# Loading only the distinct rows of the first contexts and of Wk, and filling the upper partitions on chip

## The edit

`cT[0]` and `wk` are each loaded in two transfers: partitions 0 to 63 whole, and partitions 64 to 127 of chunk 0 alone. ScalarE rounds the contexts of n = 0 in two pieces, and Wk by chunks instead of by halves of the heads, the last chunk on the lower 64 partitions alone. GpSimd makes the upper half of `c_h` from the lower partitions, and VectorE copies the lower rows of Wk, with a cast, into the upper half of `wk_h`. The low part of Wk is made in two pieces, by chunk, instead of four, and TensorE waits for all of it before the first half of the keys. `cT[1]` is loaded and rounded as before.

```diff
@@ loads (SyncE)
-            sp.dma_start(m.cT[:, 0, :, :], cT[0]).then_inc(s.cT_loaded[0], 16)
-            sp.dma_start(m.wk[:, :, :], wk).then_inc(s.wk_loaded, 16)
+            sp.dma_start(m.cT[0:SLOT, 0, :, :], cT[0, 0:SLOT]).then_inc(s.cT_loaded[0], 16)
+            sp.dma_start(m.cT[SLOT:128, 0, 0, :], cT[0, SLOT:128, 0, :]).then_inc(s.cT_loaded[0], 16)
+            sp.dma_start(m.wk[0:SLOT, :, :], wk[0:SLOT]).then_inc(s.wk_loaded, 16)
+            sp.dma_start(m.wk[SLOT:128, 0, :], wk[SLOT:128, 0, :]).then_inc(s.wk_loaded, 16)
@@ split_context (GpSimd)
-                pool.wait_ge(s.c_rounded, n + 1)
+                pool.wait_ge(s.c_rounded, 2 * n + 1)
...
-                g.tensor_tensor(upper, m.cT[SLOT:128, n, NC - 1, :], upper, ALU.subtract).then_inc(s.c_split, 1)
+                if n == 0:
+                    pool.wait_ge(s.c_rounded, 2)
+                    g.tensor_tensor(upper, m.cT[0:SLOT, 0, NC - 1, :], m.c_h[0:SLOT, 0, NC - 1, :], ALU.subtract
+                                    ).then_inc(s.c_split, 1)
+                else:
+                    g.tensor_tensor(upper, m.cT[SLOT:128, n, NC - 1, :], upper, ALU.subtract).then_inc(s.c_split, 1)
@@ TensorE, b == 0
                     pe.wait_ge(s.wk_split, 2)
+                    pe.wait_ge(s.wk_repeated, 1)
                     project_keys(0, 0, m.t_bank[0])
-                    pe.wait_ge(s.wk_split, 4)
                     project_keys(0, 1, m.t_bank[1])
@@ round_context (ScalarE)
-                act.wait_ge(s.cT_loaded[n], 16)
-                copy(m.c_h[:, n, :, :], m.cT[:, n, :, :], s.c_rounded)
+                if n == 0:
+                    act.wait_ge(s.cT_loaded[0], 32)
+                    copy(m.c_h[:, 0, 0, :], m.cT[:, 0, 0, :], s.c_rounded)
+                    copy(m.c_h[0:SLOT, 0, 1, :], m.cT[0:SLOT, 0, 1, :], s.c_rounded)
+                else:
+                    act.wait_ge(s.cT_loaded[n], 16)
+                    copy(m.c_h[:, n, :, :], m.cT[:, n, :, :], s.c_rounded)
@@ rounding of Wk (ScalarE)
-            act.wait_ge(s.wk_loaded, 16)
-            for half in range(2):
-                heads = slice(4 * half, 4 * (half + 1))
-                copy(m.wk_h[:, :, heads, 0:D],
-                     m.wk[:, :, :].rearrange("p k (h d) -> p k h d", h=HEADS)[:, :, heads, :], s.wk_rounded)
+            act.wait_ge(s.wk_loaded, 32)
+            for k, rows in ((0, slice(0, 128)), (1, slice(0, SLOT))):
+                copy(m.wk_h[rows, k, :, 0:D], by_head(m.wk[rows, k, :]), s.wk_rounded)
@@ low parts of Wk (VectorE)
-            def low_key_weights(half):
-                dve.wait_ge(s.wk_rounded, half + 1)
-                heads = slice(4 * half, 4 * (half + 1))
-                for k, rows in ((0, slice(0, 128)), (1, slice(0, SLOT))):
-                    v.scalar_tensor_tensor(m.wk_l[rows, k, heads, 0:D], by_head(m.wk[rows, k, :])[:, heads, :], 1.0,
-                                           m.wk_h[rows, k, heads, 0:D], ALU.mult, ALU.subtract).then_inc(s.wk_split, 1)
+            def repeat_key_weights():
+                dve.wait_ge(s.wk_loaded, 32)
+                v.tensor_copy(m.wk_h[SLOT:128, 1, :, 0:D], by_head(m.wk[0:SLOT, 1, :])).then_inc(s.wk_repeated, 1)
+
+            def low_key_weights(k):
+                dve.wait_ge(s.wk_rounded, k + 1)
+                rows = slice(0, 128 if k == 0 else SLOT)
+                v.scalar_tensor_tensor(m.wk_l[rows, k, :, 0:D], by_head(m.wk[rows, k, :]), 1.0,
+                                       m.wk_h[rows, k, :, 0:D], ALU.mult, ALU.subtract).then_inc(s.wk_split, 1)
...
             query_residue(1)
+            repeat_key_weights()
             low_key_weights(0)
             low_key_weights(1)
```

More of the change, by code:

```diff
@@ L215, in semaphores @@
     s.wk_split = sem("wk_split")
+    s.wk_repeated = sem("wk_repeated")
     s.wv_split = sem("wv_split")
```

## The computation

```python
# x: (32, 128, 320), ctx: (32, 128, 192); 8 heads of 40; the last 4 rows of ctx are special
enc, ca = ctx[:, :124], ctx[:, 124:]
hs = mha(x @ Wq, enc @ Wk, enc @ Wv)
ca_q1 = einsum('btc,th->bch', ca, Wq_ca)[:, indices]        # 128 rows
ca_hs1 = mha(ca_q1, x, x)
ca_hs2 = mha(ca_hs1 @ Wq, ca @ Wk_ca, ca @ Wv_ca)
out = (hs + ca_hs2) @ Wout + b_out + x
```

## Baseline

| | |
|---|---|
| time, median of 2 runs | 71.96 us (71.85 to 72.06) |
| profiled execution, its own time | 72.52 us |
| its span, slowest core (all cores) | 70.7 us (69.2 to 70.7) |
| TensorE busy | 63.5 us, 90% |
| VectorE busy | 50.8 us, 72% |
| ScalarE busy | 40.5 us, 57% |
| GpSimd busy | 29.4 us, 41% |
| granted TensorE clock, slowest core | 0.976 |
| read from memory, per core | 5.89 MB |
| chain that ended last | PE 69%, DVE 13%, DMA 7% |

### One profiled run, no edit

The page is one execution under the profiler, slowest core; times in us unless marked ns, Lnnn a source line. Parts: engine busy times, 40 slices in busy tenths (PEclk is TensorE's granted clock), DMA queues, the critical chain, the costliest instruction groups (busy, mean ns, idle before and its releaser), DMA issues.

```text
span 70.7 us, 1786 instructions; the slowest of 8 cores (69.2 to 70.7 us)
## 1 busy us (share of the span) xinstructions
PE 63.5 (90%) x647; PEld 53.9 (76%) x647; DVE 50.8 (72%) x141; ACT 40.5 (57%) x96; POOL 29.4 (41%) x50
## 2 busy tenths in 40 slices
PE   4983899869999999999999999999999998995940
PEld 3661577569899998989788997978997996993720
DVE  3070885999669549059989536999957899799950
ACT  5431319676143997984399944359981478823100
POOL 5996641700040481697550693462183485000000
PEclk9999658999999999999999999999999999999999
DMA  0978899999996000014640020000002000000013
GB/s 0 257 103 244 229 260 222 225 315 269 340 358 233 13 0 0 9 41 145 165 118 0 9 77 15 0 5 0 9 0 93 0 0 0 9 0 0 0 64 121
DMA packets 4544, 6.98 MB, mean 99 GB/s; under 512 B 840, under 2 KB 2952, under 8 KB 4536
## 3 DMA queue, kind: packets, MB, share of 16 engines
q1 hardware_dynamic: 4536, 6.87, 34.7%
HBM read 5.89 MB, written 0.98 MB: 97 GB/s over the span
## 4 chain that ended last, share of the span: by engine, by line
PE 69%; DVE 13%; DMA 7%; issue 4%; ACT 2%; SPq 1%
DMA wq<-in_wq 7%; PE s_bank L678 6%; PE t_bank L687 5%; PE r L505 5%; PE b_bank L648 4%; PE b_bank L601 4%; PE a_bank L703 4%; PE a_bank L590 4%; PE b_bank L656 4%; PE s_bank L499 3%; PE r L577 3%; PE r L506 3%; DVE maxA L1093 2%; PE r L508 2%; DVE shift L1126 2%
## 5 line engine op out<-in xcount | busy, mean ns | idle before, releaser
L461 POOL TENSOR_TENSOR p_lo<-pA,p_hi 124x512 f16<-124x512 f32 x6 | 7.2, 1206 | 8.5 <-ACT p_hi L899 7.9
L499 PE MATMUL s_bank<-warm 128*128 128x256 bf16 x35 | 7.0, 372 | 1.0 <-DVE warm L1016 1.0
L443 POOL TENSOR_TENSOR v_res<-v_nat,v_hi 124x320 f32<-124x320 f32 x4 | 3.1, 767 | 10.6 <-ACT v_nat L836 10.6
L891 ACT ACTIVATE pB<-t_bank 128x512 f32<-128x512 f32 x8 | 4.3, 596 | 4.1 <-PE t_bank L635 4.1
L499 PEld LDWEIGHTS s_bank<-warm 128*128 128x128 bf16 x35 | 4.3, 135 | 2.8 <-DVE warm L1016 1.0
L1093 DVE TENSOR_REDUCE maxB<-s_bank 128x4 f32<-128x512 f32 x8 | 5.3, 677 | 1.4 <-PE s_bank L617 1.3
L1093 DVE TENSOR_REDUCE maxA<-s_bank 128x4 f32<-128x496 f32 x8 | 5.3, 666 | 0.7 <-PE s_bank L678 0.7
L678 PE MATMUL s_bank<-kT,qT 64*128 64x124 f32 x64 | 5.7, 284 | 0.0
L1126 DVE TENSOR_TENSOR shift<-s_bank,maxA 128x496 f32<-128x496 f32 x8 | 5.4, 671 | 0.0
L687 PE MATMUL t_bank<-ident,shift 128*124 128x128 f32 x32 | 5.0, 278 | 0.3 <-DVE shift L1126 0.3
L678 PEld LDWEIGHTS s_bank<-kT,qT 64*128 64x128 f32 x64 | 4.8, 187 | 0.3 <-issue 0.2
(11 more groups left out here) (194 smaller groups left out, 211.4 us busy)
## 6 DMA issues: line engine op xcount, KB each, us to landing
x<-in_x SPq DMA_DIRECT2D x4, 256.0 KB, 9.9
xT<-in_xT SPq DMA_DIRECT2D x4, 192.0 KB, 6.6
out<-y SPq DMA_DIRECT2D x4, 160.0 KB, 1.8
cT<-in_cT SPq DMA_DIRECT2D x2, 256.0 KB, 7.8
wqT<-in_wqT SPq DMA_DIRECT2D x1, 512.0 KB, 8.0
wout<-in_wout SPq DMA_DIRECT2D x1, 480.0 KB, 9.6
vw<-vw_parts SPq DMA_DIRECT2D x3, 160.0 KB, 3.1
wq<-in_wq SPq DMA_DIRECT2D x2, 176.0 KB, 3.8
```

The costliest lines, as they stand in the source:

```text
L461: g.tensor_tensor(m.p_lo[0:SE, u, :, :], m.pA[0:SE, u, :, :], m.p_hi[0:SE, u, :, :], ALU.subtract).then_inc(s.p_split, 1)
L499: mm(m.s_bank[0][:, 0:WARM_COLS], m.warm[:, :], m.warm[:, 0:1].to_broadcast([128, WARM_COLS]), start=True, stop=True)
L891: nc.scalar.activation(m.pB[:, u, :, :], blocks(m.t_bank[u], S, PAIRS), ACT.Exp).then_inc(s.expB_made, 1)
```

## Expected

The prediction took TensorE to bound the kernel from the first key projection on, released by VectorE; 0.7 - 0.3 = 0.4 us later, less if early loads land sooner, gave 72.2 us, between 71.6 and 72.8 us.

## Timing with the edit

The kernel now needs 0.6% more time.

The changed kernel takes 72.35 us (median of 34 runs, 71.91 to 73.18) against 71.92 us before (median of 33). The ratio is 1.006, with a 95% interval of 1.0042 to 1.0079: 0.43 us slower, clear of noise and well within 2%.

A forecast was written before the change was run, and what follows sets the result against it.

The forecast's parts named there:

- the start of the first key projection sets the end: Chain of waits: nearly everything after 14.74 us is TensorE back to back, so that start sets the kernel's end.
- the cast costs 0.3 us and the low parts 0.44 us each: VectorE ahead of the first keys: TensorE waits 1.18 us behind `c_res` instead of 0.48, 0.7 us later.
- GpSimd is released 0.3 us earlier: After the first half of the contexts' rounding GpSimd starts some 0.3 us earlier; slow `c_res` on VectorE gains 0.3 us back.
- 144 KB less to load are worth nothing there: Early load queue: about 0.6 us fewer transfers, counted as nothing because only some cores wait and VectorE was still behind.
- The sum: Start of the keys: 0.7 us later less 0.3 us back, 0.4 us later in all, less if early loads land sooner.
- loads that land sooner: Early loads: the shorter queue may let them land sooner, making the loss less than 0.4 us; no separate size given.

## Afterwards

### Why the prediction was right, and where its steps were off

The prediction was 72.2 us with a range of 71.6 to 72.8; the kernel takes 72.35 us against 71.92 before, ratio 1.006. The main cause of the loss is work of VectorE in front of the first key projection: a new cast of 64x320, and a first key matmul that waits for both low parts of Wk whole instead of for half of the heads. Just ahead of that projection VectorE works through `m_st`, a piece that has nothing to do with Wk, then the residue `c_res`, then Wk. From the end of `m_st` to the first key matmul it took 1.92 us before and takes 2.36 us now, 0.44 us more, and the time grew by 0.43 us. The last column of the table is a core's span, in the mean of the eight cores and of all executions that the ratio rests on, against the kernel before.

| kernel | m_st to keys, us, mean of 8 cores, one profile | against before | ratio of times (95%) | mean span against before, us |
|---|---|---|---|---|
| before | 1.92 | | 1 | |
| contexts' part alone | 1.53 | -0.39 | 0.9963 (0.9931 to 0.9996) | -0.29 |
| Wk part alone | 2.60 | +0.68 | 1.0135 (1.0088 to 1.0181) | +0.71 |
| the change | 2.36 | +0.44 | 1.006 (1.0042 to 1.0079) | +0.44 to +0.52 |
| the change, TensorE waiting for half of the heads | 1.94 | +0.02 | 1.0013 (0.9983 to 1.0043) | +0.10 |
| the change, Wk whole from memory, no cast | 1.89 | -0.03 | 0.9987 (0.9953 to 1.002) | +0.01 |
| before, with a cast that nothing reads | 2.28 | +0.36 | 1.007 (1.0025 to 1.0114) | +0.37 |
| the change, with the loads of before | 2.56 | +0.64 | 1.0082 (1.0039 to 1.0125) | +0.61 |

The two measures agree within 0.1 us for every kernel, so what lies ahead of `m_st` has no larger part in the effect.

Step by step:

- The step that the start of the first key projection sets the end: right. From that matmul to the end of the span it is 55.9 to 56.1 us on all eight cores of both profiles. Its reason, that nearly all of the chain behind it is TensorE back to back, was too strong: on the slowest core before, TensorE had 44.0 us of those 56 and VectorE 7.4 us, nearly all of it after 56 us. None of that is touched by the change.
- The step that the cast costs 0.3 us and the low parts 0.44 us each, so that TensorE waits 1.18 us behind `c_res` instead of 0.48, 0.7 us later: right in the durations, 0.32 and 0.89 us where nothing runs beside them. The delay was a little under-counted: between instructions and up to the first matmul some 0.03 to 0.1 us are lost. From the end of `c_res` to the keys it was 0.56 and 0.57 us on cores 2 and 3 before, where GpSimd was out of the way by then, and is 1.36 us on core 5 now: 0.8 us, not 0.7. In the mean of the cores, with the part of the change that concerns Wk alone, the keys came 0.68 us later.
- The cast is shown to be a cost by itself: added to the kernel before, with nothing reading it, it cost 0.36 us in the trace and 0.7% of the time (ratio 1.007). The waiting for both low parts is shown too: with the low part in four pieces again, and the first half of the keys released after two, the kernel took 72.02 us against 72.01 before (ratio 1.0013). Without the cast, with Wk loaded whole, it took 71.77 us (ratio 0.9987). Either of the two put back brings the loss to about nothing, because the contexts' part gains about as much as one of them costs.
- The step that GpSimd is released 0.3 us earlier and gives VectorE 0.3 us back in `c_res`: about right in size, wrong in place on most cores. The contexts' part alone (the first contexts loaded, rounded and split as changed, Wk as before) made the kernel faster, 71.76 us against 72.01, and brought the keys 0.39 us nearer; added to the part that concerns Wk, it was worth 0.24 us (2.60 us from `m_st` to the keys without it, 2.36 us with it). But the prediction read the place from the slowest core, where GpSimd's last piece lay beside `c_res`. On six of the eight cores it lay beside Wk's first low part, whose four pieces took 1.20 to 1.56 us instead of 1.01. After the change `c_res` still takes 0.94 us on core 5, against 0.61 us on core 6 before, and it is the cast and the low parts that run free, on six of eight cores. Only on the two cores like the one that was read did `c_res` itself stand to gain, from 1.15 and 1.16 us to 0.94.
- The step that 144 KB less to load are worth nothing there: not contradicted by any time. ScalarE had waited for Wk on six cores, for 0.53 to 1.07 us, and now waits on two, for 0.17 and 0.44 us, so Wk does land sooner. With the loads of before put back into the change, the kernel took 72.47 us against 72.15 (ratio 1.0082), so the split transfers are not what makes it slow. The keys then came 0.20 us later in the trace, as GpSimd met the cast on five cores instead of two, and ScalarE waited for Wk on six again; but the mean span is only 0.08 us longer, so a gain is not shown.
- The sum: 0.7 - 0.3 = 0.4 us over 71.96 is 72.36 us. The prediction took some 0.15 us off for loads that land sooner, though it had counted nothing for them, and from no row. That the plain sum lies on the measured 72.35 us is in part luck: its two terms rest on the slowest core, whose meeting of the engines was not that of the others.

Why a busy neighbour costs so much: on core 5 before, the longest of the four low parts took 0.85 us and the others 0.31 us.

```profile
L1214 DVE SCALAR_TENSOR_TENSOR wk_l<-wk,wk_h x4: 309/309/850, 12.5 to 13.7; 128x160 fp32r<-128x160 f32 x2, 64x160 fp32r<-64x160 f32 x2
```

The numbers behind `x4` are the shortest, median and longest duration in ns. The long one started at 12.47, beside GpSimd's piece of 12.21 to 13.14, and ended 0.18 us after it. The other meetings look the same. Before, on the two cores where `c_res` (0.61 us alone) met that piece, it ended 0.42 and 0.43 us after it. With the part that concerns Wk alone, the cast (0.32 us alone) ended 0.17 to 0.19 us after GpSimd on the six cores where they met. So whenever it began, a VectorE instruction ended its own duration, less 0.13 to 0.19 us, after GpSimd's end.

The Trainium skill, page SBUF — State Buffer, section SBUF: two separate sides, says that VectorE and GpSimd share one pair of ports as "an **exclusive lock**, not a bandwidth split", for VectorE's instructions in a two-port mode and for those with two inputs in SBUF against a GpSimd instruction that reads SBUF: who starts second waits for the whole instruction of the other. These rows agree with it, since the end depends on GpSimd's end (0.18 us after it, for a low part of 0.31 us) and not on how long the two ran side by side. The 0.13 to 0.19 us are a part that isn't held up, and which mode the cast ran in no row shows.

### What to carry to other kernels

Before trading a transfer for work on chip, look at what the work is put in front of. Here 144 KB less to load gave nothing that the times show, and VectorE had no wait to hide work in: 0.32 us of cast there were 0.36 us of delay. An operation made wider to save instructions (0.89 us in two instead of 1.02 in four) is later for whoever could have started on its first half. And read where two engines meet on every core, not on the slowest one alone, which may be the exception.

### What the runs showed of the hardware that had not been expected

- The cast of 64x320 took 0.32 us alone and 0.61 to 0.75 us when it began beside a GpSimd subtraction. The cost runs both ways: GpSimd's piece of 64x256 took 0.73 us, and 0.93 us when `c_res` had begun ahead of it.
- From the second of the new transfers on, an issue occupied SyncE of core 5 for 0.57 to 0.58 us, that of `caT`, which didn't change, among them; before, each of these took 0.42 to 0.43 us. In the traces the long ones are those that follow a transfer of 64 partitions: with the contexts' part alone the second transfer of `cT` and that of `wk` behind it took 0.58 and 0.57 us, and `caT`, now behind a whole `wk`, 0.42 us. What makes them longer was not tried. With two issues more, the load of Wv was issued at 8.16 us instead of 6.58. That cost nothing here: on core 5 ScalarE began to round Wv at 13.80 us, against 13.98 before.

```profile
5.21 0.58 SPq L363 DMA_DIRECT2D cT<-in_cT  x1
5.83 0.58 SPq L364 DMA_DIRECT2D wk<-in_wk  x1
6.46 0.58 SPq L365 DMA_DIRECT2D wk<-in_wk  x1
7.08 0.57 SPq L366 DMA_DIRECT2D caT<-in_caT  x1
...
8.16 0.43 SPq L368 DMA_DIRECT2D wv<-in_wv  x1
```
